# A two-tile group moved from the end to the start of a fused convolution and feed-forward kernel, with weight splitting moved into the convolution

## What was changed

The two-tile group becomes group 0 and the last group is full (`first_tile`, `pairs_before` and `tiles` replace the products with `GT`). Wo and the combined first feed-forward matrix are loaded into the space of the first v chunk once the convolution is done with it, and split in the last eight chunks: ScalarE copies the high parts after chunks 3 to 6 of these (counted from 0), GpSimd subtracts for the low parts. `groups` then splits only fc2, at passes 2 and 4 of its first step. The convolution's ScalarE stream no longer waits for its last y stores; the queue in `groups` does, and it loads the first two y parts and the constants ahead of that wait, x, the other y parts and fc2 behind it. bu and b1 are loaded in the convolution. In the last steps the sum of the group before comes behind the feed-forward's inputs, and the last group's result is stored in two parts. The rest of the diff renames counts in the same way.

```diff
 
...
+def tiles(g):
+
+    return (GT if g else GT - SHORT) if 0 <= g < GROUPS else 0
+
+
+def pairs_before(g):
+
+    return 0 if isinstance(g, int) and g <= 0 else GT // 2 * g - SHORT // 2
+
+
+def first_tile(g):
+
+    return 2 * pairs_before(g)
+
...
+    SPLIT_AT = 3
...
-        y_stored = [[sem(f"yB_stored{i}{half}") for half in range(2)] for i in range(2)]
+        y_stored = env.y_stored
+        w_loaded, w_hi, w_lo = [sem(f"wB_loaded{i}") for i in range(4)], sem("wB_hi"), sem("wB_lo")
+        w_raw = [env.w_stage[i // 2].rearrange("p (i k n) -> p i k n", i=2, k=k)[:, i % 2] for i, k in enumerate((DC // 2, DC // 2, 1, 1))]
+        w_src = [d["L0_conv_Wo"].rearrange("(k p) n -> p k n", p=P)[:, i * DC // 2:(i + 1) * DC // 2, :] for i in range(2)]
+        w_src += [env.w1_dram.rearrange("(k p) n -> p k n", p=P)[:, i:i + 1, :] for i in range(LC)]
+        w_halves = [[w[:, i * DC // 2:(i + 1) * DC // 2, :] for w in env.wo] for i in range(2)] + [[w[:, i:i + 1, :] for w in env.w1] for i in range(LC)]
...
+            for i, (hi, lo) in enumerate(w_halves):
+                pool.wait_ge(w_hi, i + 1)
+                nc.gpsimd.tensor_tensor(lo, w_raw[i], hi.bitcast(F32), ALU.subtract).then_inc(w_lo, 1)
...
+                if s == 1 and last and tt == 0:
+                    sp.wait_ge(bank_ready, BANKS * n)
+                    for i, src in enumerate(w_src):
+                        sp.dma_start(w_raw[i], src).then_inc(w_loaded[i], 16)
...
+            for t, name in ((env.bu, "bu"), (env.b1, "b1")):
+                sp.dma_start(t[:], d[name]).then_inc(env.b_loaded, 16)
             sp.wait_ge(T_ready, CHUNKS)
-            load_xt(sp, env, 0, GT)
+            load_xt(sp, env, 0, tiles(0))
...
+            def split_high(i):
+                act.wait_ge(w_loaded[i], 16)
+                nc.scalar.copy(w_halves[i][0], w_raw[i]).then_inc(w_hi, 1)
...
-            with act.Fori(1, VCH // 2) as j:
+            with act.Fori(1, VCH // 2 - 1) as j:
                 for s in range(2):
                     for tt in range(TPV):
                         chunk(j, s, tt, False)
             for s in range(2):
-                for half in range(2):
-                    act.wait_ge(y_stored[s][half], 16 * CHUNKS // 2)
+                for tt in range(TPV):
+                    chunk(VCH // 2 - 1, s, tt, False)
+                    if s == 1 and 0 <= tt - SPLIT_AT < len(w_halves):
+                        split_high(tt - SPLIT_AT)
...
         pieces = []
-        for src, (hi, lo) in ((d["L0_conv_Wo"], env.wo), (env.w1_dram, env.w1), (d["fc2_wT"], env.w2)):
-            src = src.rearrange("(k p) n -> p k n", p=P)
-            for i in range(2):
-                k = slice(i * src.shape[1] // 2, (i + 1) * src.shape[1] // 2)
-                pieces.append((src[:, k, :], hi[:, k, :], lo[:, k, :]))
-        WO = 2
+        w2_rows, (w2_hi, w2_lo) = d["fc2_wT"].rearrange("(k p) n -> p k n", p=P), env.w2
+        for i in range(2):
+            k = slice(i * HC // 2, (i + 1) * HC // 2)
+            pieces.append((w2_rows[:, k, :], w2_hi[:, k, :], w2_lo[:, k, :]))
+        W2_AT = (2, 4)
...
+            for par in range(2):
+                for half in range(2):
+                    sp.wait_ge(env.y_stored[par][half], 16 * (CHUNKS // 2 - CHUNKS // (2 * DC)))
+            load_y(0, 0, tiles(0))
+            load_constants()
+            load_y(0, 1, tiles(0))
+            for par in range(2):
+                for half in range(2):
+                    sp.wait_ge(env.y_stored[par][half], 16 * CHUNKS // 2)
+            load_x(0, tiles(0))
+            for m in range(2, YR):
+                load_y(0, m, tiles(0))
             for i, (src, _, _) in enumerate(pieces):
-                if i == WO:
-                    load_constants()
-                    load_x(0, GT)
-                    for m in range(YR):
-                        load_y(0, m, GT)
-                if i >= 2:
-                    sp.wait_ge(w_lo, i - 1)
-                sp.dma_start(stage(i), src).then_inc(staged[i % 2], 16)
+                sp.dma_start(stage(i), src).then_inc(staged[i], 16)
...
             def step(g, cur, prev, last, nxt, age):
-                if last:
-                    sp.wait_ge(out_ready, GT // 2 * (g - 2) + last // 2)
-                    result = r if prev else xt
-                    sp.dma_start(token_pairs(out_rows, g - 2, last), in_pairs(result, last)).then_inc(out_stored, 16)
+                if last and prev:
+                    sp.wait_ge(out_ready, pairs_before(g - 2) + last // 2)
+                    sp.dma_start(token_pairs(out_rows, g - 2, last), in_pairs(r, last)).then_inc(out_stored, 16)
+                for t in range(0 if prev else last // 2):
+                    sp.wait_ge(out_ready, pairs_before(g - 2) + t + 1)
+                    rows = token_pairs(out_rows, g - 2, last)[:, t:t + 1, :]
+                    sp.dma_start(rows, in_pairs(xt, last)[:, t:t + 1, :]).then_inc(out_stored, 16)
...
                 def use_h(q):
+                    if age == 1 and q == 0:
+                        pe.wait_ge(w_lo, len(pieces))
...
             def split_high(i):
-                act.wait_ge(staged[i % 2], 16 * (i // 2 + 1))
+                act.wait_ge(staged[i], 16)
                 nc.scalar.copy(pieces[i][1], stage(i)).then_inc(w_hi, 1)
 
-            for i in range(GT):
+            for i in range(tiles(0)):
                 high(0, i)
-            for i in range(WO):
-                split_high(i)
-            act.wait_ge(const_loaded, 16 * CONSTS)
             act.wait_ge(col_set, 1)
+            act.wait_ge(env.b_loaded, 16 * 2)
...
-                        if age == 0 and WO + m < len(pieces):
-                            split_high(WO + m)
+                        if age == 0 and m in W2_AT:
+                            split_high(W2_AT.index(m))
...
-            for i in range(GT):
+            nc.vector.memset(half_col[:], 0.5).then_inc(col_set, 1)
+            for i in range(tiles(0)):
                 low(0, i)
-            for i in range(WO):
-                split_low(i)
-            nc.vector.memset(half_col[:], 0.5).then_inc(col_set, 1)
-            dve.wait_ge(const_loaded, 16 * CONSTS)
-            nc.vector.tensor_scalar(b2[:], b2[:], 0.5, None, ALU.mult).then_inc(b2_halved, 1)
-            dve.wait_ge(b2_halved, 1)
...
+                def last_sum(t):
+                    if t == 0:
+                        dve.wait_ge(lln_ready, g - 1)
+                        dve.wait_ge(r_ready, first_tile(g - 2) + last)
+                    add_sum(g - 2, t, r if prev else xt)
+
                 for m in range(DC):
-                    if m < last // 2:
-                        if m == 0:
-                            dve.wait_ge(lln_ready, g - 1)
-                            dve.wait_ge(r_ready, GT * (g - 2) + last)
-                        add_sum(g - 2, m, r if prev else xt)
+                    if cur and m < last // 2:
+                        last_sum(m)
...
-                        if age == 0 and WO + m < len(pieces):
-                            split_low(WO + m)
+                        if age == 0 and m in W2_AT:
+                            split_low(W2_AT.index(m))
+                        if age == 0 and m == 1:
+                            dve.wait_ge(const_loaded, 16 * CONSTS)
+                            nc.vector.tensor_scalar(b2[:], b2[:], 0.5, None, ALU.mult).then_inc(b2_halved, 1)
+                            dve.wait_ge(b2_halved, 1)
...
+                            if not cur:
+                                for t in range(last // 2):
+                                    last_sum(t)
...
+                if age == 0:
+                    for i in range(nxt):
+                        low(g + 1, i)
+                if not cur and not prev:
+                    for t in range(last // 2):
+                        last_sum(t)
...
-                        elif 0 <= m - (LAST_NORM_AT + 2) < cur:
-                            second_norm(g, m - (LAST_NORM_AT + 2), age, xt)
-                    if 0 <= m - SPLIT_AT < nxt:
+                        elif m > LAST_NORM_AT + 1 and (m - LAST_NORM_AT) % 2 == 0 and (m - LAST_NORM_AT) // 2 <= cur:
+                            second_norm(g, (m - LAST_NORM_AT) // 2 - 1, age, xt)
+                    if age and 0 <= m - SPLIT_AT < nxt:
                         low(g + 1, m - SPLIT_AT)
...
+            low.close()
+            env.wo, env.w1 = parts("wo", [P, DC, E]), parts("w1", [P, LC, HID])
+            env.w_stage = [place((2 * i + 1) * DC * E, DC * E) for i in range(2)]
             convolve(nc, d, env)
-        env.wo = parts("wo", [P, DC, E])
-        env.w1, env.w2 = parts("w1", [P, LC, HID]), parts("w2", [P, HC, LL])
+        env.w2 = parts("w2", [P, HC, LL])
```

More of the change, by code:

```diff
@@ L68 @@
 GROUPS = -(-TILES // GT)
+SHORT = GROUPS * GT - TILES
 LN1_EPS, LN2_EPS, RMS_EPS = 1e-6, 1e-5, 1e-6
@@ L658, in _ @@
             load_v(act, env, 0, 0, 1, *FIRST_PIECES[LAST_PIECE:])
+def tiles(g):
```

(123 more changed lines are left out.)

## The computation

```python
# x: (64, 14, 14, 512) float32; u, v, y: 1024 channels
def gtu2d_forward(x, ...):
    u = silu(x @ Wu + bu)
    v = silu(x @ Wv + bv)
    a = rpe_mlp(positions)             # 27*27 relative positions x 1024 channels
    y = conv2d_fft(v, a)               # per channel, 14x14 image
    return u * y @ Wo + bo

x = x + gtu2d_forward(layernorm(x), ...)
t = to_tokens(x)                       # 64*196 = 12544 tokens
ll, lh, hl, hh = haar_dwt2(layernorm(t))        # 2x2 blocks of (token, channel)
h = gelu(interp(ll, 512) @ fc1_w.T + fc1_b)     # 2048 wide
t = t + haar_idwt2(h @ fc2_w.T + fc2_b, lh, hl, hh)
```

## Where the time went without the edit

| | |
|---|---|
| median of 3 runs | 2921.53 us (2915.27 to 2927.14) |
| the profiled execution: time, span | 2903.6 us, 2901.8 us |
| PE busy | 2795.6 us (96%) |
| DVE busy | 1945.5 us (67%) |
| ACT busy | 1001.3 us (35%) |
| POOL busy | 346.9 us (12%) |
| mean granted TensorE clock | 0.982 |

### Profiler output for the unedited kernel

The page is one execution under the profiler, slowest core; times in us unless marked ns, Lnnn a source line. Parts: engine busy times, 40 slices in busy tenths (PEclk is TensorE's granted clock), DMA queues, the critical chain, the costliest instruction groups (busy, mean ns, idle before and its releaser), DMA issues.

```text
span 2901.8 us, 50397 instructions
## 1 busy us (share of the span) xinstructions
PE 2795.6 (96%) x17050; PEld 2405.1 (83%) x17050; DVE 1945.5 (67%) x3798; ACT 1001.3 (35%) x1901; POOL 346.9 (12%) x303
## 2 busy tenths in 40 slices
PE   8999999999789999799999999999999999999998
PEld 6767877877688889688888888888888888888888
DVE  4456556555578898666667667777766666667674
ACT  5223333333223333323333333333333333333333
POOL 2021001011200000011111111111111111111120
PEclk9999999999999999999999999999999999999997
DMA  3356676676799998622222332222222222222310
GB/s 137 125 169 169 173 211 165 176 205 183 168 294 322 310 329 266 226 66 74 73 72 75 92 89 76 73 72 72 86 83 77 72 72 72 72 72 79 93 47 23
DMA packets 327543, 385.21 MB, mean 133 GB/s; under 512 B 89185, under 2 KB 239457, under 8 KB 321966
## 3 DMA queue, kind: packets, MB, share of 16 engines
q1 hardware_dynamic: 202782, 274.95, 31.1%
q10 hardware_dynamic: 124656, 108.91, 14.1%
HBM read 221.20 MB, written 162.53 MB: 132 GB/s over the span
## 4 chain that ended last, share of the span: by engine, by line
PE 56%; DVE 1%; issue 1%; SPq 0%; DMA 0%; ACT 0%; POOL 0%; DVEq 0%; POOLq 0%
PE work L1032 28%; PE acc L1032 18%; PE ffn L1032 10%; SPq L952 0%; PE ffn L1057 0%; DMA x<-in_fc_wT 0%; DMA x<-w_scratch 0%; DVE zh L1269 0%; DVE u L1266 0%; ACT w_hi L1132 0%; DVE s L1215 0%; DVE zl L1271 0%; DVE xtl L1198 0%; DVE r L1244 0%; DVE w_lo L1221 0%
## 5 line engine op out<-in xcount | busy, mean ns | idle before, releaser
L1153 ACT ACTIVATE u<-work,bu 128x512 f32<-128x512 f32 (+1 forms) x200 | 136.2, 681 | 778.8 <-PE work L1032 702.9
L1301 DVE TENSOR_TENSOR hl<-hf,hh 128x256 fp32r<-128x256 f32 (+1 forms) x400 | 168.0, 420 | 326.0 <-ACT hh L1173 326.0
L688 DVE STREAM_TRANSPOSE T<-xt 128x672 f32<-128x672 f32 x448 | 344.6, 840 | 56.2 <-PE psB L794 51.9
L1032 PE MATMUL work<-xth,wu_hi 128*128 128x512 f32 (+1 forms) x800 | 316.6, 396 | 10.5 <-DVE xtl L1198 10.5
L1032 PE MATMUL acc<-wo_hi,zh 128*128 128x512 f32 x784 | 310.8, 396 | 12.8 <-DVE zl L1271 12.8
L596 PE MATMUL psVA<-wv_hi,xthA 128*128 128x512 f32 x784 | 319.4, 407 | 0.0
L1032 PE MATMUL work<-xtl,wu_hi 128*128 128x512 f32 (+1 forms) x800 | 314.0, 392 | 0.0
L1032 PE MATMUL work<-xth,wu_lo 128*128 128x512 f32 (+1 forms) x800 | 313.7, 392 | 0.0
L596 PE MATMUL psVA<-wv_lo,xthA 128*128 128x512 f32 x784 | 311.2, 397 | 0.0
L596 PE MATMUL psVA<-wv_hi,xtlA 128*128 128x512 f32 x784 | 310.9, 397 | 0.0
L1032 PE MATMUL acc<-wo_hi,zl 128*128 128x512 f32 x784 | 310.8, 396 | 0.0
(11 more groups left out here) (133 smaller groups left out, 5550.4 us busy)
## 6 DMA issues: line engine op xcount, KB each, us to landing
y_scratch<-yB ACTq DMA_DIRECT2D x128, 392.0 KB, 8.4
xA<-in_x SPq DMA_DIRECT2D x98, 256.0 KB, 3.4
xt_scratch<-xtA SPq DMA_DIRECT2D x98, 256.0 KB, 3.5
xt<-xt_scratch SPq DMA_DIRECT2D x24, 1024.0 KB, 7.6
x<-in_x SPq DMA_DIRECT2D x24, 1024.0 KB, 5.2
out<-r SPq DMA_DIRECT2D x24, 1024.0 KB, 5.2
y<-y_scratch SPq DMA_DIRECT2D x232, 98.0 KB, 2.7
xt<-rel_kernel SPq DMA_DIRECT2D x256, 74.5 KB, 7.1
```

The source lines that it names most:

```text
L688: tr = nc.vector.transpose(turned[:, :, jj], windows)
L1032: mm = nc.tensor.matmul(out, a[p], b[q], start=(first and i == 0), stop=(last and i == 2))
L1153: nc.scalar.activation(u[:, m % 2, 0:n], work[m % 2][:, 0:n], ACT.Silu, bias=bu[:, m:m + 1]).then_inc(u_ready, 1)
L1301: nc.vector.tensor_tensor(hl[:, m % HR, 0:pairs], hf[:, m % 2, 0:pairs], hh[:, m % HR, 0:pairs].bitcast(F32), ALU.subtract).then_inc(hl_re ...
```

## Measured

About level: a run takes 0.49% less time than it did.

| | before | changed |
|---|---|---|
| median | 2918.32 us (2913.89 to 2927.14, 7 runs) | 2899.62 us (2892.01 to 2915.61, 7 runs) |
| profiled execution: span | 2901.8 us | 2912.9 us |
| ratio, changed to before | | 0.9951, 95% interval 0.9927 to 0.9974 |

The change makes the kernel about half a per cent faster: 14 us by the ratio, 19 by the medians. The profiled execution of the changed kernel was its second longest (2914.75 us), so the two spans can't be subtracted; the stretches have to be compared one by one.

The account below looks back on a forecast made before the run. TensorE was taken to bound the kernel, so the two ends of the group phase decide. Terms of -4, -4, -15, +3.5 and +3 us sum to -16.5 us: 2905 us predicted, range 2886 to 2926.

Parts of the forecast that it names:

- The gap before the first group shrinks by 4 us: Between convolution and first group: TensorE's 7.27 us gap falls to about 3.5 us, -4 us, with only two tiles split first.
- The first step loses 12.5 us over its work where it lost 16.5: First step of the groups, 22.4 us of work: Wo is ready but fc2 queues behind y loads; -4 us.
- The two-tile feed-forward falls from about 31 to 16 us, -15: Leftover tiles' feed-forward, moved from the tail to between full groups: 16 us at the 2.4 GHz level, -15 us.
- The end costs 3.5 us more: New tail: a full group's feed-forward restarts slowly after its gap and ends on two sums and stores, +3.5 us.
- The last convolution chunks cost 3 us more: Last convolution chunks, VectorE busy 19.55 of 20 us: 4 MB of loads and GpSimd subtractions beside them, +3 us.
- The strongest other side, 2935 us: Two-tile feed-forward drops the clock again, full one runs at 1.2 GHz (+20), fc2 stalls longer: about 2935 us; slower: 0.14.
- Its third part: In the first step, fc2 stalls longer than predicted; no separate size or chance given.

## Review

### Why the prediction's total was right and one of its steps wrong

The main cause of the measured outcome is not the move of the two-tile group but the rest of the change, above all that the first step of the group phase no longer loads and splits Wo and the first feed-forward matrix. With the whole change but the two-tile group left at the end, the kernel took 0.9948 of the time before (0.9929 to 0.9967), as good as the whole change (0.9951, and 0.9938 when timed again); its first step fell from 61.25 to 47.39 us for the same four tiles, with TensorE busy throughout, and the gap ahead of it from 7.3 to 5.1 us. With the two-tile group moved and nothing else, the ratio was 1.0004 (0.9985 to 1.0022). Of those 16.0 us, 2.2 are the gap, where ScalarE no longer waits for the last y stores, and 3.2 are a wait at the end of the first step that went when VectorE split the next group's tiles ahead of its sums, a part of the diff that its description leaves out and the prediction did not count. The other 10.7 belong to the early loads and splits and to the new order of the loads together; their shares were not measured.

Point by point, the prediction was 16.5 us less, 2905 us; 2899.6 was measured, 14 us less by the ratio and 19 by the medians:

- *The gap before the first group shrinks by 4 us.* Right: 7.27 to 3.92 us.
- *The first step loses 12.5 us over its work where it lost 16.5, so 4 us are won.* This is the step that failed. It lost 17.1: 39.45 us for 22.4 us of matmuls. I had seen that fc2 queues behind the y loads, but gave too little for it. The queue issues 16 y loads at 0.6 us each, fc2 is issued 10.9 us after the first matmul and lands after 16.5; TensorE idles 9.4 us and restarts at the 1.2 GHz level, a granted clock of 0.50 in the stretch around its restart: of the 17.1 us, 10.6 are idle time and 6.5 slower matmuls. With four tiles in the first step and fc2 landing after 15.2 us, TensorE did not wait for it.
- *The two-tile feed-forward falls from about 31 to 16 us, -15.* Right in size and in mechanism: 30.6 us at a granted clock of 0.51 before, 16.4 at 1.00 in the second step, with 16 passes at 1.92 and at about 1.02 us. It is not the net worth of the move. Of the same edit come the first step's thinner cover, 13 to 14 us in both pairs of kernels that differ by the move (its loss goes from 16.6 to 29.8 with the old splits, from 2.7 to 17.1 with the early ones), and a full feed-forward at the end that takes 24.5 to 26.1 us for 22.7 us of work and ends with 2 us more of sums and stores.
- *Not in the prediction:* the last step with u and z. With two tiles it took 52.3 us for 45.1 of work, as TensorE waited for VectorE's work on the group before, 3.6 us in one wait; with four tiles it took 69.4 for 67.4. That is 5 us less lost, of which the move alone gave 2.5 (72.1 us for 67.4 with nothing else changed). It covered the first step's miss of 4.6 us, so that the total came out as it did is in part luck.
- *The end costs 3.5 us more.* It was 3.4 in the feed-forward, which restarted at 0.50, and 2.1 behind it, less 0.6 in the gap ahead: nearly 5. When the same program ran again, the feed-forward kept 1.00 and took 24.5 us, and the end cost 3.5. So the slow restart, which the prediction gave as a reason, does not come each time.
- *The last convolution chunks cost 3 us more with the loads and GpSimd's subtractions beside them.* From the last v_chunk matmul to the last of the convolution it is 45.6 us before, 47.0 and 46.2 in two executions of the changed kernel: about 1. Four subtractions of 4.6 us each on GpSimd did not slow VectorE's transposes: fourteen took 10.76 us with one of them beside them, as with none.
- *The strongest other side, 2935 us,* did not come: the two-tile feed-forward kept the 2.4 GHz level in its new place, and the full one at the end was back at it after some 6 us (0.50, then 1.00) in one execution and never left it in another. Its third part, a longer stall by fc2, did come.

The clock's part is seen in one pair of stretches: the same two-tile feed-forward, entered from dense work, runs at 1.00 for its 16 us; entered after a gap of 3.5 us, with only two transposes in it, it runs at 0.51 for 30 us, although weight loads then fill 30.3 of 30.6 us. The Trainium skill's page "TensorE: Matmul & The Clock Gate" (section "Why this matters for your kernels") warns of idle gaps between bursts of matmuls because the clock falls back; this case's traces agree with that for the gap of 3.5 us at the end of the kernel before and the one of 9.4 in the first step. They also show that a gap of 3.0 us ahead of the last feed-forward lowered the clock in one execution of the changed kernel and not in another. That issuing fc2 10 us earlier won only some 3 to 4 us of the first step (35.3 against 38.5 and 39.5) is the queue's order: VectorE then waited 7.7 us for a y part behind fc2, issued 5.6 us after the first matmul where it was 2.6 in the changed kernel. The same skill's page "DMA: Bandwidth & Descriptors" (section "Two DMAs through the same engine are not ordered") says that within one queue of one DMA engine descriptors start in order. The loads of that y part, which took 3.7 to 5.1 us to land behind 2 MB of fc2 and 2.0 to 2.8 us ahead of it, fit that.

What stays open: why TensorE's level comes back within a full feed-forward and not within a two-tile one was not tested. Nor was a later place for fc2's splits: the first step does not use fc2, and waits for it because ScalarE and VectorE split it between the step's own passes.

### What to carry to other kernels

A short remainder group cost here wherever its neighbours had nothing to overlap with: at the end it ran at half the clock, at the start it was too short to hide the loads of the weights. Before moving it, add up what the first and the last step must cover, because the move takes cover away at one end while it repairs the other; here that was 13 to 14 us against the 14 of the feed-forward. Work that must be done before a phase (loading and splitting its weights) is better moved into the slack of the phase ahead, which with a new order of the loads and of VectorE's work brought the 15 us without the move; and a stage that varies by 20 us between executions has to be taken out before two profiles are compared.

### What the runs showed that was not expected

- The two-tile feed-forward at the end ran at a granted clock of 0.51 and 0.55 for 30 us in both kernels that have it there, with TensorE busy for 30.6 of 30.6 and 29.7 of 30.2 us.
- The convolution up to its last eight chunks took 347.6, 350.8, 352.8, 354.9, 360.0 and 369.1 us in six executions whose code for it is the same in its work; from 783 to 1131 us the granted clock was 0.96 in the shortest and 0.91 in the longest.
- The same program showed two clocks in the same place: after a gap of 3.0 us its last feed-forward ran at 0.50 for the first 6 us in one execution (26.1 us) and at 1.00 throughout in the other (24.5 us).
